# Retention as one product a tile and head over block-diagonal values, in a fused token-selection, attention and expert kernel

## What was changed

Retention was 256 products a group, each of 32 rows by 32 by 16 (a sequence, a head). It becomes 32 products a group, one for each tile and head: the contraction runs over all 128 tokens of the tile, and the values of that head stand as four diagonal blocks of 32 rows by 16 columns in a 128 by 64 matrix, the rest of which is zero. The four blocks are written by four ScalarE copies of 32 partitions each, in place of one copy of 128; the zeros are set once, in the memory that later holds the second norm. The result has the token in its sequence on the partitions (32 a tile), with head, sequence and channel in the row, and the transposes that follow put the tokens back in order. Besides:

- the selection of the second half moves from step 2 to step 1, and the copy of its indices to the end of step 1;
- the loads of the experts' weights, two experts at a time, each wait for a norm of the retention of a group;
- the buffers of the rows to be scattered are three and not two;
- the second norm's means come first in VectorE's step, and for the last groups ScalarE makes the rows before the tanh.

```diff
+            nc.gpsimd.memset(hn2[:, :, :], 0.0).then_inc(s_vzero, 1)
...
             def values_out(g):
                 act.wait_ge(s_v, g + 1)
-                nc.scalar.activation(values[:, g % 2, :, :].rearrange("p t d -> p (t d)"), pscore[:, 3], ACT.Copy).then_inc(s_vc, 1)
+                if g == 0:
+                    act.wait_ge(s_vzero, 1)
+                for b in range(4):
+                    rows = slice(T * b, T * b + T)
+                    last = nc.scalar.activation(vblk[rows, g % 2, :, :, b, :],
+                                                pscore[rows, 3, :].rearrange("p (t h d) -> p t h d", t=GT, h=HEADS), ACT.Copy)
+                last.then_inc(s_vc, 1)
...
             def retention(g):
-                for t in range(GT):
-                    for h in range(HEADS):
-                        for b in range(4):
-                            rows = slice(T * b, T * b + T)
-                            last = pe.matmul(ps_r[rows, t * D + h * DH:t * D + (h + 1) * DH],
-                                             prob[rows, g % 2, h // 2, t, h % 2 * T:(h % 2 + 1) * T],
-                                             values[rows, g % 2, t, h * DH:(h + 1) * DH], start=True, stop=True)
+                for h in range(HEADS):
+                    for t in range(GT):
+                        last = pe.matmul(ps_r[t * T:(t + 1) * T, h * 4 * DH:(h + 1) * 4 * DH],
+                                         prob[:, g % 2, h // 2, t, h % 2 * T:(h % 2 + 1) * T],
+                                         vblk[:, g % 2, t, h, :, :].rearrange("p b d -> p (b d)"), start=True, stop=True)
...
             def turn_normed(g):
-                for j in range(GT):
-                    last = pe.transpose(ps_y[:, j * P:(j + 1) * P], normed[:, j, :], ident)
+                in_order = ps_y[:, :].rearrange("p (j b t) -> p j b t", j=GT, b=4)
+                for b in range(4):
+                    last = pe.transpose(in_order[:, :, b, :], normed[:, b, :], ident)
...
# VectorE: norm_heads reads ps_r as (head, sequence, channel) and writes normed as (sequence, head, channel)
...
# SyncE, the experts' weights
             for e in range(E):
+                sp.wait_ge(s_norm, e // 2 + 1)
                 sp.dma_start(w1_s[:, e, 0:HID], w1[e]).then_inc(s_wbig, 16)
                 sp.dma_start(w2_s[:, e, :, :], ...).then_inc(s_wbig, 16)
...
# VectorE, step(s)
                 if here(s):
                     minus_mean1(s, s)
+                if here(s - 3):
+                    minus_mean2(s - 3, s)
                 if here(s - 2):
                     norm_heads(s - 2, s)
...
-                if here(s - 3):
-                    minus_mean2(s - 3, s)
...
-                if s == 2:
-                    select(1)
-                    nc.vector.tensor_copy(w1_s[:, :, HID:HID + HC], ...)
...
+                if s == 1:
+                    select(1)
                 if here(s - 2):
                     residual(s - 2)
+                if s == 2:
+                    nc.vector.tensor_copy(w1_s[:, :, HID:HID + HC], ...)
                 if s < G + 2:
                     inverse_roots(s)
+                if s == 1:
+                    index_out(1)
...
# TensorE, step(s): index_turn(1) from the middle of step 2 to the end of step 1
# ScalarE, step(s): xhat(s - 3) ahead of tanh(s - 2) where no group s is left
# xrow and pos: ROWBUF = 3 buffers, g % ROWBUF in place of g % 2, three semaphores of the scatters
```

More of the change, by code:

```diff
@@ L54 @@
 FIRST = 4
+ROWBUF = 3
 STATE = GT + GT * HEADS + 2 * GT
@@ L165, in program @@
         qeo = sb("qeo", [P, GT, 2, P])
-        values = sb("values", [P, 2, GT, D])
+        vblk = hn2[:, :, :].rearrange("p t d -> p (t d)").rearrange("p (a t h b d) -> p a t h b d", a=2, t=GT, h=HEADS, b=4)
         gateT = sb("gateT", [P, 3, GN])
@@ L172, in program @@
         xnT = sb("xnT", [P, GN])
-        xrow = sb("xrow", [P, 2, 2, GT, XW])
-        pos = sb("pos", [P, 2, 2 * GT], U32)
+        xrow = sb("xrow", [P, ROWBUF, 2, GT, XW])
+        pos = sb("pos", [P, ROWBUF, 2 * GT], U32)
         topg, topig = sb("topg", [P, GT, 8]), sb("topig", [P, GT, 8], U32)
@@ L248, in program @@
         s_xr, s_pos, s_tc, s_rt, s_e2 = (sem(n) for n in ("s_xr", "s_pos", "s_tc", "s_router", "s_e2"))
-        s_scat = [sem("s_scattered0"), sem("s_scattered1")]
+        s_scat = [sem(f"s_scattered{i}") for i in range(ROWBUF)]
+        s_vzero = sem("s_vzero")
         s_zrow, s_pad, s_ztile = sem("s_zero_rows"), sem("s_padded"), sem("s_zero_tile")
@@ L336, in _ @@
             sp.wait_ge(s_tabT, 1)
-            for odd in range(2):
-                sp.wait_ge(s_scat[odd], 16 * TILES)
+            for buf in range(ROWBUF):
+                sp.wait_ge(s_scat[buf], 16 * 2 * GT * len(range(buf, G, ROWBUF)))
             sp.wait_ge(s_pad, 16 * E)
@@ L383, in scatter @@
                         nc.gpsimd.indirect_dma_start(
-                            out=routed, out_offset=bass.IndirectOffsetOnAxis(ap=pos[:, g % 2, n:n + 1], axis=0),
-                            in_=xrow[:, g % 2, choice, t, :], in_offset=None).then_inc(s_scat[g % 2], 16)
+                            out=routed, out_offset=bass.IndirectOffsetOnAxis(ap=pos[:, g % ROWBUF, n:n + 1], axis=0),
+                            in_=xrow[:, g % ROWBUF, choice, t, :], in_offset=None).then_inc(s_scat[g % ROWBUF], 16)
             for half in range(HALVES):
@@ L440, in xhat @@
                 act.wait_ge(s_nm2, g + 1)
-                if g >= 2:
-                    act.wait_ge(s_scat[g % 2], g // 2 * 2 * GT * 16)
+                if g >= ROWBUF:
+                    act.wait_ge(s_scat[g % ROWBUF], g // ROWBUF * 2 * GT * 16)
                 for j in range(GT):
                     n = g * GT + j
-                    last = nc.scalar.activation(xrow[:, g % 2, 0, j, 0:D], hsel_g(g, j), ACT.Identity,
+                    last = nc.scalar.activation(xrow[:, g % ROWBUF, 0, j, 0:D], hsel_g(g, j), ACT.Identity,
                                                 scale=rstd23[:, 1, n:n + 1], bias=nm23[:, 1, n:n + 1])
@@ L487, in step @@
                     ln_out(s)
+                if here(s - 3) and not here(s):
+                    xhat(s - 3)
                 if here(s - 2):
                     tanh(s - 2)
-                if here(s - 3):
+                if here(s - 3) and here(s):
                     xhat(s - 3)
@@ L577, in prepare @@
                 nc.vector.tensor_copy(earlier[:, :], cst[:, C_EARLIER:C_EARLIER + P]).then_inc(s_prep, 1)
-                for odd in range(2):
+                for buf in range(ROWBUF):
                     for choice in range(2):
-                        nc.vector.tensor_scalar(xrow[:, odd, choice, :, D], cst[:, C_TOKEN:C_TOKEN + GT],
-                                                choice + 2.0 * GN * (odd - 2), None, ALU.add)
+                        nc.vector.tensor_scalar(xrow[:, buf, choice, :, D], cst[:, C_TOKEN:C_TOKEN + GT],
+                                                choice + 2.0 * GN * (buf - ROWBUF), None, ALU.add)
             dve.wait_ge(s_x0, 16)
@@ L631, in select, with index_out @@
                                         ALU.mult).then_inc(s_spread, 1)
+            def index_out(half):
                 dve.wait_ge(s_idxps, half + 1)
@@ L677, in norm_heads @@
                 grstd = root_all[:, (s - 1) % 2, GT:GT + GT * HEADS]
-                nc.vector.tensor_tensor(normed[:, :, :].rearrange("p t (h d) -> p (t h) d", d=DH),
-                                        ps_r[:, :].rearrange("p (a d) -> p a d", d=DH),
-                                        grstd.unsqueeze(2).to_broadcast([P, GT * HEADS, DH]), ALU.mult).then_inc(s_norm, 1)
+                nc.vector.tensor_tensor(normed[:, :, :].rearrange("p b (h d) -> p h b d", d=DH),
+                                        ps_r[:, :].rearrange("p (h b d) -> p h b d", h=HEADS, b=4),
+                                        grstd.rearrange("p (h b) -> p h b", h=HEADS).unsqueeze(3).to_broadcast([P, HEADS, 4, DH]),
+                                        ALU.mult).then_inc(s_norm, 1)
             def choose(g):
@@ L718, in place @@
                                                    rank[:, :, :].unsqueeze(1).to_broadcast([P, 2, GT, E]), ALU.mult))
-                if g >= 2:
-                    dve.wait_ge(s_scat[g % 2], g // 2 * 2 * GT * 16)
+                if g >= ROWBUF:
+                    dve.wait_ge(s_scat[g % ROWBUF], g // ROWBUF * 2 * GT * 16)
                 route_step(nc.vector.tensor_reduce(posf[:, :, :], rank_pick[:, :, :, :], AX_X, ALU.add))
-                nc.vector.tensor_scalar(xrow[:, g % 2, :, :, D], xrow[:, g % 2, :, :, D], 4.0 * GN, None, ALU.add)
-                nc.vector.tensor_copy(pos[:, g % 2, :], posf[:, :, :].rearrange("p k t -> p (k t)")).then_inc(s_pos, 1)
+                nc.vector.tensor_scalar(xrow[:, g % ROWBUF, :, :, D], xrow[:, g % ROWBUF, :, :, D], 2.0 * ROWBUF * GN, None, ALU.add)
```

(27 more changed lines are left out.)

## The computation

```python
# x: (128, 256, 128) f32.  Blocks of 128 tokens, the 16 best of each are kept.
scores = einsum('bsd,d->bs', x, W[0]) + b[0]
_, top_idx = top_k(scores.reshape(B, n_blocks, 128), 16)
h = take_along_axis(x, sel_idx)                      # (128, 32, 128): T = 32 tokens a sequence
# retention, 8 heads of 16, inside each sequence of 32 tokens
def retention(x):
    q, k, v = heads(x @ W_Q), heads(x @ W_K), heads(x @ W_V)
    scores = einsum('bhtd,bhsd->bhts', q, k) / sqrt(16)
    return einsum('bhts,bhsd->bhtd', scores * decay, v)
n = layernorm(h)
h = h + silu(n @ W_G + group_norm(retention(n)) * gn_w + gn_b) @ W_O
# experts: 8 experts, 2 a token, 128 -> 512 -> 128, gelu; mixed by softmax; layer norms around them
return h + moe(layernorm(h))
```

## The kernel as it stood

| | |
|---|---|
| median of 3 runs | 450.29 us |
| lowest, highest | 447.81, 461.18 us |
| the profiled execution's own time | 453.5 us |
| its span in the trace | 451.7 us |
| busy: PE, PEld, DVE, ACT, POOL | 334.7, 285.6, 268.8, 210.0, 180.4 us |
| granted TensorE clock, mean | 0.823 |
| chain that ended last | PE 57%, issue 12%, DVE 11%, DMA 7%, POOL 6%, ACT 4% |
| retention products (L1008) in that chain | 7% of the span |
| retention products, instructions | 2048 matmuls, 2048 weight loads |

### One profiled run, no edit

How to read it: one execution, slowest core, us unless ns; L and a number is a source line. 1 busy time by engine, 2 the same in 40 slices (tenths; PEclk the granted TensorE clock), 3 DMA queues, 4 the chain that set the end, 5 groups by cost and what they waited for, 6 DMA issues and landing times.

```text
span 451.7 us, 14522 instructions
## 1 busy us (share of the span) xinstructions
PE 334.7 (74%) x4889; PEld 285.6 (63%) x4889; DVE 268.8 (60%) x1407; ACT 210.0 (46%) x574; POOL 180.4 (40%) x188
## 2 busy tenths in 40 slices
PE   0979787587967879586432199999999999955570
PEld 0979565365665667466321199999999999941120
DVE  2986898148667696485756135555545555414984
ACT  1212242225444264233220177777777777732662
POOL 0006700007442625426467225455555555541322
PEclk9999995857688597786555579999999999996967
DMA  6999405902100101001012212222222222209222
GB/s 239 427 381 424 178 7 144 298 4 55 43 28 25 41 20 43 28 26 43 26 47 78 70 36 67 68 66 70 62 71 64 71 66 71 67 10 339 80 70 70
DMA packets 35840, 45.42 MB, mean 101 GB/s; under 512 B 6029, under 2 KB 29745, under 8 KB 33856
## 3 DMA queue, kind: packets, MB, share of 16 engines
q1 hardware_dynamic: 30432, 34.03, 22.8%
q0 software_dynamic: 5344, 10.53, 7.3%
HBM read 33.43 MB, written 11.57 MB: 100 GB/s over the span
## 4 chain that ended last, share of the span: by engine, by line
PE 57%; issue 12%; DVE 11%; DMA 7%; POOL 6%; ACT 4%; SPq 1%; DVEq 1%; POOLq 0%; ACTq 0%
PE bank L1119 15%; PE pscore L1128 13%; PE bank L1008 7%; POOL routed L383 4%; DMA arena<-x 3%; PE pscore L1023 3%; PE bank L1016 3%; PE bank L942 2%; PE bank L1111 2%; DVE stats L638 2%; PE pscore L969 1%; PE pscore L1036 1%; DMA hsel<-x,index 1%; PE pscore L1039 1%; PE bank L986 1%
## 5 line engine op out<-in xcount | busy, mean ns | idle before, releaser
L397 POOL DMA_INDIRECT pairs<-yslot,dest x71 | 74.0, 1043 | 77.5 <-DVE dest L871 73.1
L522 ACT ACTIVATE hid<-bank,w_now 128x128 f32<-128x128 f32 x284 | 81.0, 368 | 32.7 <-PE bank L1119 32.7
L383 POOL DMA_INDIRECT routed<-xrow,pos x64 | 64.1, 1001 | 68.2 <-DVE pos L723 50.8
L1119 PE MATMUL bank<-xT,w_now 128*128 128x128 f32 x568 | 78.7, 283 | 1.4 <-ACT hid L522 0.6
L1128 PE MATMUL pscore<-arena,hid 128*128 x568 | 76.0, 277 | 0.4 <-ACT hid L522 0.4
L1119 PEld LDWEIGHTS bank<-xT,w_now 128*128 128x128 f32 x568 | 70.7, 196 | 4.8 <-issue 3.5
L1128 PEld LDWEIGHTS pscore<-arena,hid 128*128 128x128 f32 x568 | 70.0, 194 | 0.6 <-issue 0.6
L372 POOL DMA_INDIRECT hsel<-x,index x32 | 30.7, 959 | 88.6 <-DVE index L633 79.4
L845 DVE COPY w_now<-arena 128x516 f32 x71 | 30.8, 433 | 45.9 <-issue 39.8
L604 DVE CUSTOM_DVE_ANT_0 arena<-arena,tokw 128x128 f32<-128x128 f32 x192 | 41.4, 285 | 8.7 <-DMA tokw<-L_tok_W 4.6
L1008 PE MATMUL bank<-values,prob 32*32 32x16 f32 x2048 | 30.2, 201 | 21.3 <-issue 19.0
(11 more groups left out here) (163 smaller groups left out, 569.9 us busy)
## 6 DMA issues: line engine op xcount, KB each, us to landing
arena<-x SPq DMA_DIRECT2D x15, 1024.0 KB, 12.6
xin<-routed SPq DMA_DIRECT2D x71, 64.5 KB, 1.9
arena<-L_ffn_W SPq DMA_DIRECT2D x16, 256.0 KB, 6.0
arena<-pairs SPq DMA_DIRECT2D x8, 512.0 KB, 7.8
out<-gateT SPq DMA_DIRECT2D x8, 256.0 KB, 2.3
pairs<-yslot,dest POOLq DMA_INDIRECT x71
routed<-xrow,pos POOLq DMA_INDIRECT x64, 2.4
arena<-x SPq DMA_DIRECT2D x1, 768.0 KB, 5.4
```

The costliest lines, as they stand in the source:

```text
L383: nc.gpsimd.indirect_dma_start(out=routed, out_offset=bass.IndirectOffsetOnAxis(ap=pos[:, g % 2, n:n + 1], axis=0), in_=xrow[:, g % 2, cho ...
L397: nc.gpsimd.indirect_dma_start(out=pairs, out_offset=bass.IndirectOffsetOnAxis(ap=dest[:, u:u + 1], axis=0), in_=yslot[:, u, :], in_offset ...
L522: nc.scalar.activation(hid[:, u % 2, c, :], bank[2 + u % 2][:, c * P:(c + 1) * P], ACT.Gelu_apprx_tanh, bias=w1_now[:, u % 2, HID + c:HID ...
L1119: last = pe.matmul(bank[2 + n % 2][:, c * P:(c + 1) * P], w1_now[:, n % 2, c * P:(c + 1) * P], xT[:, n % 2, :], start=True, stop=True)
```

## On the chip

Faster: a run takes 5.8% less time than it did.

| | before | after |
|---|---|---|
| median | 449.05 us (4 runs) | 423.79 us (4 runs) |
| lowest, highest | 447.03, 461.18 us | 419.63, 427.99 us |
| span of the profiled execution | 451.7 us | 423.6 us |
| busy PE, DVE, ACT | 334.7, 268.8, 210.0 us | 309.3, 267.9, 223.4 us |
| granted TensorE clock, mean | 0.823 | 0.850 |

The ratio is 0.9421 with a 95% interval of [0.93, 0.9541]: the kernel is 5.8% faster. Ratios here leave out executions more than 1.5% slower than the fastest of the same kernel, so they need not equal the ratio of two medians.

The account below looks back on a forecast made before the run. The attention steps were taken as bound by a loop through TensorE, ScalarE and VectorE holding the retention. Retention less copies gave -14 us, the index wait -4: -18 us in sum, so 432 us, range 419 to 444.

Parts of the forecast that it names:

- Retention, foretold to fall by 3.3 us a group: Retention products on the attention loop: 6.0 us a group was to become 2.7, taken between 3.6 one after another and 1.8 overlapped.
- The clock: TensorE in the attention steps: five more pieces a step at the low level cost 33 us, giving 465 us; slower 0.06.
- The copies of the values: ScalarE, on the attention loop: one copy of 0.50 us becomes four of the same row length, +1.5 us a group.
- The selection: Step 2: VectorE's 4.98 us wait for the turned indices should nearly vanish, -4 us.
- The weight loads I count as nothing: Spread loads of the experts' weights: counted as no gain or cost in the sum.
- The third row buffer: Rows to be scattered: counted as nothing, since GpSimd's scatters set the end of the stage and are not fewer.
- only -1.8 a group: Attention loop: retention's saving of 3.3 us less 1.5 for the copies, -14 us over eight groups.

## Afterwards

### Why the prediction was right, and which terms were mis-sized

The forecast was 432 us, from 419 to 444, and faster; the kernel takes 423.8 us, a ratio of 0.942 [0.930, 0.954] to the kernel before.

**The main cause: TensorE spends 4.4 us a group less on the retention, and the retention stood on the loop of the attention steps.** With the new retention alone in the kernel before, the time was 425.1 us (ratio 0.926 [0.918, 0.935]); with the old retention put back into the changed kernel it was 457.8 us (1.013 [1.008, 1.018]). All of the gain comes from the retention, none from the placement of the rest. From the first to the last masking of probabilities the seven steps took 136.3 us before and take 106.3; with the new retention alone they take 103.7, and with the old one put back 136.0.

**Retention, foretold to fall by 3.3 us a group, fell by 4.4** (6.1 to 1.7 over seven groups). This is the term of the sum that was mis-sized. The estimate reasoned that the 32 products would lie halfway between running one after another (3.6 us) and overlapping like the pair scores' tiles (1.8 us). At the full granted clock they took 1.10 us, less than either; at half clock, where five of the eight groups ran, 1.94 us or a little more. The 256 small ones had needed, in a step of the kernel before, 4.1 us of work and 2.0 us of issue idle, in which TensorE waited for nothing that its instructions' semaphores show; that idle is gone from the retention. A likely reason for it, which the forecast didn't look for, is the loading of code. All eleven issue stretches of at least 0.9 us at the small products of retention and pair scores have a 16 KB transfer of the instruction queue that began in them or at most 1.6 us ahead, and with fewer instructions these transfers fell from 24 to 15 between 60 and 200 us. Not every transfer brings a stall, and no run here changed the code's loading alone, so this stays a coincidence in time and not a shown cause.

**The clock, named as the strongest way to a slower kernel, moved on balance the other way.** In the kernel before, the output product behind the retention ran at 0.50 of full speed (the 1.2 GHz level) in all eight groups, 2.08 us each, and the keys' product mostly so. In the kernel after, four groups had both at 1.00 (2.4 GHz), with 1.16 us for the output product. Over the groups the output product gave back 0.64 us a group, the keys' 0.75 and the transposes of the rows 0.37. Against it, the pair scores slowed by 0.4 us a group, because they now ran at 0.50 in five of eight groups, and so did the new retention. The Trainium skill, "TensorE: Matmul & The Clock Gate", section "What's actually happening", says that a monitor of how busy TensorE has been sets its clock, at half or full rate; the trace agrees in the two levels, 0.50 and 1.00. What lowered it stays open. The old retention cannot be the whole reason: in four of its eight groups the clock had fallen 1.1 to 3.0 us before the first small product (at 145.1 us in the step that starts at 147.8). And with three quarters of the small products left out, the retention ran at full clock in five groups, yet the clock fell behind it, and the keys' product still took 1.04 us an instruction.

**The copies of the values, foretold at +1.5 us a group on the loop, were sized rightly as work, but weigh about half of that in time.** By the profile they are 4 x 0.586 - 0.61 = 1.7 us more a group. With a single copy (block columns left wrong) the kernel took 414.1 us, by the ratios 11.6 us less than the change; of this only 6.5 us lie in the attention stage, 0.8 us a group. The rest is the expert stage, the same code, which happened to take 5.5 us less. VectorE's chain ends almost as late as the copies do, and takes over without them.

**The selection, foretold at -4 us, was right alone and not in company.** Moved alone it gave a ratio of 0.990 [0.981, 0.999], 4.5 us, and the attention stage ended 6.0 us earlier. The placement as a whole gave nothing or less: beside the new retention the last scatter ended at 219.6 us with it and at 217.8 without it.

**"The weight loads I count as nothing" was too simple.** With the old products, placement as a whole, spread loads among it, made the kernel 1.3% slower, and the issue idle at the retention rose from 5.6 to 11.4 us over three groups, while the DMA engines were 28% busy instead of 13%. The end of the attention stage did not move by it (251.5 us against 252.4): of the 6.0 us that the selection gained alone 0.9 were left, and the idle is the likeliest taker. With the new products and the loads spread, that idle is gone. Sending the loads at once brought 0.98 us of it back in one group, and the kernel took 429.9 us against 423.8. Whether it is the spread loads that cost with the old products, or the changed orders of the engines, was not taken apart. The third row buffer brought nothing that shows at the end of the stage: the rows of the last group were ready at 204.89 us, and GpSimd came to them only at 209.69; from the placing of the seventh group to the end of the scatters it took 20.5 us before and 20.7 after.

**Where the rest of the gain stopped.** Sum for one group, by the two profiles: -4.4 for the retention, -1.8 for the clock in three products, +1.7 for the copies, -4.5 in all, 31.5 us over seven steps against 30.0 measured. This agreement is in part chance, since the sum leaves out terms of both signs: the pair scores' slowing (+0.4 us a group), their issue idle (6.8 us to 1.3 over the groups) and the selection. The forecast's terms had only -1.8 a group. Beyond this VectorE is the next bound: with one copy, and with a quarter of the old products, the steps settle at 14.0 and 14.1 us with a chain that is nearly all VectorE; the changed kernel's are 14.2 to 15.6 from the second to the last. Of the 32.8 us by which the last scatter ends earlier, the span keeps 28.1; the expert stage took 3.3 us more in that profile, and it varies by more than that between kernels that don't touch it.

**How much of it was luck.** The direction and the place of the gain were reasoned and are shown. The total came near by errors that offset each other: the attention stage gained 32.8 us where 18 were forecast, 4 of those 18 for a move that brought nothing in company, and in the profiled execution an expert stage 3.3 us slower hid part of the excess.

### What to carry to other kernels

Many small products on a loop can cost more than their busy time: count the issue idle at their line, and look at the clock granted to whatever comes behind them. They were 2.4 us and, less what the pair scores lost to the clock, 1.4 us a group here, against 1.7 us of extra copies that laying the operand out with zeros took. Where issue idle is large, look whether transfers of the instruction queue stand beside it. Before costing a gain on one engine, add up the next engine's step: VectorE's 14.0 us held back both the kernel with one copy and the one with a quarter of the products. Test placement together with the products it lives beside: a move worth 1% alone vanished in a package that made the kernel 1.3% slower with the old products. And read a difference of a few microseconds at the end of the stage that was changed, not in the total alone.

### What the runs showed that was not expected

- A ScalarE copy of 32 partitions by 512 took 586 ns, one of 128 partitions by 512 took 610 ns, and 613 ns when written with the same strides as the four: here the row length counted and not the number of partitions, so splitting by partitions multiplied the cost.
- 32 products over all 128 rows and 32 columns of weights, four tiles side by side, took 1.10 us in all at the full clock, 34 ns a product of 64 columns, each of two instructions. Small 32-by-32 products of one instruction went as fast as 1.96 us for 128 at half clock, 15 ns each, and 0.73 us for 64 at full clock, 11 ns each. The Trainium skill, "TensorE: Matmul & The Clock Gate", section "Wait — 56ns, not 53.3ns?", gives a floor of about 25 ns from start to start however small the product is; in this trace the packed tiles go below it, and the measurement decides.
- The same expert stage of 71 slots took between 142 and 154 us in eight profiles of kernels that don't change it, which is more than some of the effects looked for; the end of the stage before it was the steadier measure.
